# Kernel study: the mix for K moved from the end of a loop step into the next step, with new instruction orders on every engine

**Profile.** The page is one execution under the profiler, slowest core; times in us unless marked ns, Lnnn a source line. Parts: engine busy times, 40 slices in busy tenths (PEclk is TensorE's granted clock), DMA queues, the critical chain, the costliest instruction groups (busy, mean ns, idle before and its releaser), DMA issues.

```text
span 909.5 us, 12174 instructions
## 1 busy us (share of the span) xinstructions
PE 870.9 (96%) x3712; PEld 690.5 (76%) x3712; DVE 760.3 (84%) x1411; ACT 543.2 (60%) x871; POOL 284.9 (31%) x486
## 2 busy tenths in 40 slices
PE   4999999999999999999999999999999999999996
PEld 3778777778777787877878777787877877778885
DVE  5998797987979879797987979879798887978673
ACT  4487554846557484564856548474565855648552
POOL 3544314134131333224134131332224233241214
PEclk9999999999999999999999999999999999999999
DMA  9014334153342524335143441524325143331002
GB/s 334 1 48 93 46 86 101 46 101 66 64 92 58 106 67 91 47 76 106 49 95 54 82 92 53 106 72 74 65 71 106 54 92 47 83 57 47 1 1 92
DMA packets 254999, 68.74 MB, mean 76 GB/s; under 512 B 237440, under 2 KB 237440, under 8 KB 254464
## 3 DMA queue, kind: packets, MB, share of 16 engines
q1 hardware_dynamic: 254976, 68.46, 33.6%
HBM read 22.29 MB, written 16.78 MB: 43 GB/s over the span
## 4 chain that ended last, share of the span: by engine, by line
PE 26%; DVE 26%; ACT 13%; SPq 12%; issue 9%; DVEq 7%; POOL 3%; DMA 3%; ACTq 0%; POOLq 0%
SPq L191 12%; DVEq L851 7%; PE kr L284 4%; PE kr L285 4%; PE kr L286 4%; PE av L284 4%; PE av L286 4%; DVE x L974 4%; PE av L285 4%; ACT mix_hi L588 3%; ACT mixf L583 3%; DVE x L963 3%; DMA x1T<-x1n 3%; DVE mixf L947 2%; DVE mix_lo L951 2%
## 5 line engine op out<-in xcount | busy, mean ns | idle before, releaser
L1319 POOL TENSOR_TENSOR smalls<-smalls 128x2 f32<-128x2 f32 (+2 forms) x118 | 45.5, 386 | 436.0 <-DVE smalls L852 435.7
L947 DVE SCALAR_TENSOR_TENSOR mixf<-x1T,vecs,mixf 128x512 f32<-128x512 f32 x128 | 90.3, 746 | 57.5 <-ACT mixf L583 57.4
L850 DVE BATCH_NORM_STATS2 smalls<-x 128x6 f32<-128x512 f32 x192 | 129.5, 674 | 4.4 <-DMA x<-in_x_dram 4.3
L583 ACT ACTIVATE mixf<-x1T,smalls 128x512 f32<-128x512 f32 x128 | 87.0, 718 | 59.6 <-DMA x1T<-x1n 59.3
L1372 POOL TENSOR_TENSOR x<-x,sig 128x512 f32<-128x512 f32 x60 | 76.7, 1300 | 142.0 <-ACT sig L529 142.0
L284 PE MATMUL kr<-wr_hi,mix_hi 128*128 128x512 f32 x240 | 96.1, 401 | 14.1 <-DVE mix_lo L951 14.1
L1321 POOL TENSOR_TENSOR smalls<-smalls 128x2 f32<-128x2 f32 (+2 forms) x118 | 103.7, 879 | 9.2
L284 PE MATMUL kr<-mix_hi,wk_hi 128*128 128x512 f32 x256 | 102.3, 400 | 2.2 <-issue 1.2
L284 PE MATMUL av<-wv_hi,ka_hi 128*128 128x512 f32 x256 | 102.5, 400 | 0.3
L284 PE MATMUL av<-wd_hi,xT_hi 128*128 128x512 f32 x256 | 101.2, 395 | 0.0
L285 PE MATMUL kr<-mix_lo,wk_hi 128*128 128x512 f32 x256 | 101.1, 395 | 0.0
(11 more groups left out here) (130 smaller groups left out, 1898.6 us busy)
## 6 DMA issues: line engine op xcount, KB each, us to landing
x<-in_x_dram SPq DMA_DIRECT2D x15, 1024.0 KB, 5.4
out_dram<-x SPq DMA_DIRECT2D x15, 1024.0 KB, 4.3
xTs<-xn SPq DMA_DIRECT2D x224, 64.0 KB, 2.3
x1T<-x1n SPq DMA_DIRECT2D x224, 64.0 KB, 2.3
x<-in_x_dram SPq DMA_DIRECT2D x4, 256.0 KB, 4.3
x<-in_w_d_dram SPq DMA_DIRECT2D x1, 1024.0 KB, 9.3
x<-in_w_k_dram SPq DMA_DIRECT2D x1, 1024.0 KB, 11.3
xTs<-in_w_v_dram SPq DMA_DIRECT2D x1, 1024.0 KB, 13.5
```

Source lines behind the costliest of these rows:

```text
L583: nc.scalar.mul(mixf[:, c, 1:].rearrange("p (b k) -> p b k", b=TB), x1T[:, :, c, :], (nmu_r if for_r else nmu_k)[:, c:c + 1]).then_inc(pre ...
L850: v.bn_stats(stats[:, kind, tb % 2, :], in_ap).then_inc(bn[kind], 1)
L947: v.scalar_tensor_tensor(mixed, x1T[:, :, c, :], mu, mixed, ALU.mult, ALU.add).then_inc(mixf_done, 1)
```

**Starting point.**

| | us |
|---|---|
| median of 3 runs (910.06 to 911.8) | 911.21 |
| the profiled execution | 911.25 |
| its span, first to last instruction | 909.5 |
| PE busy in the span | 870.9 (96%) |
| DVE busy | 760.3 (84%) |
| ACT busy | 543.2 (60%) |
| POOL busy | 284.9 (31%) |

**Computes.**

```python
delta = softplus(xn @ Wdelta + bdelta);  a_log = delta * -softplus(A)      # xn = layernorm(x)
b_bar = delta * (xn @ Wb + bb)
cum   = clip(cumsum(a_log, time), -20, 20)
h     = exp(cum) * cumsum(b_bar * exp(-shifted(cum)), time)
x1    = x + layernorm(h @ Wc + bc + xn @ Wd + bd)
x1n   = layernorm(x1);  prev = x1n one time step earlier
xr    = mu_r * x1n + (1 - mu_r) * prev;  xk = mu_k * x1n + (1 - mu_k) * prev
r     = sigmoid(xr @ W_r.T);  k = square(relu(xk @ W_k.T))
y     = x1 + layernorm(r * (k @ W_v.T))
```

**Change tried.** K's mix of tile u (`mix_col0`, four `scale_prev`, four `mix`, four `mix_round`, four `mix_lo_part`) no longer ends step u, but stands in step t = u + 1: on DVE behind `softplus_clamp` and `decay_sum`, on ACT behind `softplus_exp_log`. On PE, K's first product stands behind three `att_x` instead of two, and one `att_x` instead of two lies between K and R. The other orders are laid out anew: `u4_block(t - 2, 3)` goes behind K's first relu on ACT, `xn_block` goes ahead of it, `x1_shift` and the last two `k_lo` go forward on DVE. At the start the loads are sorted anew: three blocks of x come first, then Wdelta, Wb, the fourth block and the small vectors; Wk moves to the end of the loads. No instruction is added or removed. The diff of `step()` and of the loads; `first()` and `last()` have the same kind of edits on all engines and are left out:

```diff
@@ SP first()
                 load_block(0)
-                load_weight(1)
-                load_vectors()
                 load_block(1)
                 load_block(2)
                 load_weight(0)
+                load_weight(1)
                 load_block(3)
+                load_vectors()
                 load_x(1, 0)
                 load_weight(2)
-                load_weight(6)
+                load_weight(4)
+                load_weight(5)
                 load_weight(3)
                 load_weight(8)
-                load_weight(4)
                 load_weight(7)
-                load_weight(5)
+                load_weight(6)
@@ PE step()
                 proj_z(t)
-                proj_b(t)
                 att_x(t, 0)
                 att_x(t, 1)
+                proj_b(t)
+                att_x(t, 2)
                 k_product(u, 0)
                 k_product(u, 1)
                 k_product(u, 2)
                 k_product(u, 3)
-                att_x(t, 2)
                 att_h(t, 0)
                 att_h(t, 1)
+                att_x(t, 3)
                 att_h(t, 2)
-                att_x(t, 3)
                 att_h(t, 3)
@@ ACT first(), its beginning
                 weight_hi(0, 0)
+                xn_block(0, 0, 0)
                 weight_hi(1, 0)
-                xn_block(0, 0, 0)
                 xn_block(0, 0, 1)
@@ ACT step()
+                load_exp_log()
+                u4_block(t - 2, 2)
+                softplus_exp_log(t)
+                scale_prev(u, 0, 0)
+                scale_prev(u, 0, 1)
+                scale_prev(u, 0, 2)
+                scale_prev(u, 0, 3)
+                mix_round(u, 0, 0)
+                mix_round(u, 0, 1)
+                xn_block(t + 1, 1 - par, 0)
+                mix_round(u, 0, 2)
+                mix_round(u, 0, 3)
+                xn_block(t + 1, 1 - par, 1)
                 scale_prev(u, 1, 0)
-                load_exp_log()
+                xn_block(t + 1, 1 - par, 2)
+                decay(t)
+                xn_block(t + 1, 1 - par, 3)
                 scale_prev(u, 1, 1)
-                u4_block(t - 2, 2)
+                k_relu(u, 0)
+                k_hi(u, 0)
                 u4_block(t - 2, 3)
-                softplus_exp_log(t)
                 scale_prev(u, 1, 2)
                 scale_prev(u, 1, 3)
-                k_relu(u, 0)
-                k_hi(u, 0)
+                k_relu(u, 1)
                 k_square(u, 0)
-                xn_block(t + 1, 1 - par, 0)
-                xn_block(t + 1, 1 - par, 1)
-                k_relu(u, 1)
                 k_hi(u, 1)
-                decay(t)
-                xn_block(t + 1, 1 - par, 2)
                 k_relu(u, 2)
                 k_square(u, 1)
-                xn_block(t + 1, 1 - par, 3)
+                k_hi(u, 2)
+                k_square(u, 2)
                 k_relu(u, 3)
                 mix_round(u, 1, 0)
-                k_hi(u, 2)
+                k_hi(u, 3)
                 mix_round(u, 1, 1)
                 mix_round(u, 1, 2)
                 mix_round(u, 1, 3)
...
                 u4_block(u, 0)
                 u4_block(u, 1)
-                scale_prev(t, 0, 0)
-                scale_prev(t, 0, 1)
-                scale_prev(t, 0, 2)
-                mix_round(t, 0, 0)
-                scale_prev(t, 0, 3)
-                mix_round(t, 0, 1)
-                mix_round(t, 0, 2)
-                mix_round(t, 0, 3)
@@ DVE step()
-                softplus_clamp(t)
+                mix_col0(u, 1 - par, 0)
                 ln1_stats(t + 1, 1 - par, j + par, 0)
                 ln1_stats(t + 1, 1 - par, j + par, 1)
+                softplus_clamp(t)
                 ln1_stats(t + 1, 1 - par, j + par, 2)
                 ln1_stats(t + 1, 1 - par, j + par, 3)
                 decay_sum(t, par)
+                mix(u, 0, 0)
+                mix(u, 0, 1)
+                mix(u, 0, 2)
+                mix(u, 0, 3)
+                mix_lo_part(u, 0, 0)
+                mix_lo_part(u, 0, 1)
+                mix_lo_part(u, 0, 2)
+                mix_lo_part(u, 0, 3)
+                decay_steps(t)
+                input_term(t)
                 mix_col0(u, 1 - par, 1)
-                decay_steps(t)
+                mix(u, 1, 0)
+                recurrence(t, par)
+                mix(u, 1, 1)
+                turn_xn(t + 1)
                 k_lo(u, 0)
-                input_term(t)
-                mix(u, 1, 0)
-                mix(u, 1, 1)
                 mix(u, 1, 2)
-                recurrence(t, par)
-                mix(u, 1, 3)
                 state_split(t, par)
                 k_lo(u, 1)
-                turn_xn(t + 1)
+                mix(u, 1, 3)
                 att_sum(t, par, j, 0)
                 mix_lo_part(u, 1, 0)
+                att_stats(t, par, 0)
                 mix_lo_part(u, 1, 1)
+                mix_lo_part(u, 1, 2)
+                mix_lo_part(u, 1, 3)
                 att_sum(t, par, j, 1)
-                mix_lo_part(u, 1, 2)
...
-                mix_col0(t, par, 0)
-                k_lo(u, 2)
-                k_lo(u, 3)
                 xT_lo_block(t + 1, 0)
                 turn_x1n(t, 0)
-                turn_x1n(t, 1)
                 gate(u, 0)
                 xT_lo_block(t + 1, 1)
+                turn_x1n(t, 1)
                 gate_stats(u, 0)
...
                 xT_lo_block(t + 1, 3)
                 gate(u, 3)
                 gate_stats(u, 3)
-                mix(t, 0, 0)
-                mix(t, 0, 1)
-                mix(t, 0, 2)
-                mix_lo_part(t, 0, 0)
-                mix(t, 0, 3)
-                mix_lo_part(t, 0, 1)
-                mix_lo_part(t, 0, 2)
-                mix_lo_part(t, 0, 3)
@@ POOL step()
                 y_scales(t - 2, par, 1)
                 y_add(t - 2, par, 2)
+                scales(0, 0, TB, 4 * t + 8, t + 5)
                 y_add(t - 2, par, 3)
-                scales(0, 0, TB, 4 * t + 8, t + 5)
```

More of the change, by code:

```diff
@@ L466, in last @@
                 k_product(NT - 2, 2)
+                att_h(NT - 1, 0)
                 k_product(NT - 2, 3)
-                att_h(NT - 1, 0)
-                att_x(NT - 1, 2)
                 att_h(NT - 1, 1)
+                att_h(NT - 1, 2)
                 att_x(NT - 1, 3)
-                att_h(NT - 1, 2)
                 att_h(NT - 1, 3)
@@ L661, in first @@
                 mix_round(0, 0, 2)
+                decay(1)
+                mix_round(0, 0, 3)
                 scale_prev(0, 1, 0)
[L663 to L665 removed]
+                weight_hi(7, 2)
                 scale_prev(0, 1, 1)
+                scale_prev(0, 1, 2)
+                weight_hi(7, 3)
                 k_relu(0, 0)
[L668 removed]
+                scale_prev(0, 1, 3)
                 k_hi(0, 0)
[L670 removed]
+                k_relu(0, 1)
                 k_square(0, 0)
+                k_hi(0, 1)
                 xn_block(2, 0, 0)
[L673 to L675 removed]
+                k_square(0, 1)
                 xn_block(2, 0, 1)
[L677 to L679 removed]
                 k_relu(0, 2)
                 k_hi(0, 2)
+                xn_block(2, 0, 2)
+                k_square(0, 2)
                 k_relu(0, 3)
@@ L686, in first @@
                 mix_round(0, 1, 3)
+                weight_hi(8, 2)
+                xn_block(2, 0, 3)
                 k_hi(0, 3)
-                k_square(0, 2)
+                weight_hi(8, 3)
                 sigmoid(0, 0)
+                sigmoid(0, 1)
+                sigmoid(0, 2)
                 k_square(0, 3)
-                sigmoid(0, 1)
                 x1n_block(1, 1, 0)
-                sigmoid(0, 2)
+                sigmoid(0, 3)
                 x1n_block(1, 1, 1)
@@ L1069, in first @@
                 att_stats(0, 0, 1)
+                xT_lo_block(1, 2)
                 att_stats(0, 0, 2)
-                xT_lo_block(1, 1)
                 att_add(0, 0, 0)
+                att_sum(0, 0, 0, 3)
+                xT_lo_block(1, 3)
+                att_stats(0, 0, 3)
                 att_add(0, 0, 1)
-                xT_lo_block(1, 2)
-                xT_lo_block(1, 3)
-                att_sum(0, 0, 0, 3)
                 x1_stats(0, 0, 0)
-                att_stats(0, 0, 3)
                 x1_stats(0, 0, 1)
-                softplus_clamp(1)
                 att_add(0, 0, 2)
                 att_add(0, 0, 3)
+                softplus_clamp(1)
                 x1_stats(0, 0, 2)
@@ L1085, in first @@
                 decay_sum(1, 1)
+                x1_shift(0, 0)
                 decay_steps(1)
                 ln1_stats(2, 0, 1, 0)
-                ln1_stats(2, 0, 1, 1)
-                input_term(1)
                 mix(0, 0, 0)
@@ L1104, in first @@
                 mix(0, 1, 1)
-                x1_shift(0, 0)
                 mix(0, 1, 2)
                 mix(0, 1, 3)
+                k_lo(0, 0)
                 att_sum(1, 1, 0, 0)
@@ L1110, in first @@
                 att_stats(1, 1, 0)
+                k_lo(0, 1)
                 att_stats(1, 1, 1)
-                k_lo(0, 0)
```

(17 more changed lines are left out.)

249 lines of the change are left out of this document (124 added, 125 removed).

**Effect.** New time over old: 0.9731, so faster.

The changed kernel takes 886.49 us (885.91 to 887.78), the kernel before beside it 911.46 us (910.06 to 911.8): a ratio of 0.9731, 95% interval 0.9716 to 0.9747, so 25 us or 2.7% faster. The forecast was 886. The profiled execution took 886.24 us, with 884.4 of span.

What follows compares the result with a forecast made beforehand. PE was taken as the bound, losing 1.84 us a loop step, 1.29 of it waiting at R. From 911.25, 22.6 for the loop and 2.8 for the start gave 885.85, so 886; main case 882 to 891, 8-in-10 range 881 to 899.

Steps and rivals of the forecast that it cites:

- The bound: PE in the loop: 228 matmuls without loss take 53.05 us a step, against 54.89 on average before.
- R's wait: PE's wait at R's first matmul for R's last `mix_lo`, 1.29 us in the step read; predicted to vanish.
- The loop: Steps 2 to 14: predicted gain 13 x (54.89 - 53.05 - 0.1) = 22.6 us.
- The floor: Length of a loop step without any PE loss, worked out as 11.11 + 180 x 0.233 = 53.05 us.
- The restart at K: PE's restart at K's first matmul in each loop step, charged at 0.1 us because cover was about 0.1.
- K may start at T+13.6: DVE's work through K's mix sums to 13.6 us after T, the step's first `proj_z` matmul; PE comes at T+13.9.
- each 0.1 us costs 1.3 us in all: If K's mix loses its cover, every 0.1 us of lateness per step adds 1.3 us in total.
- The hidden waits: Softplus ends T+5.8, x1T lands T+6.4, store leaves T+20.2 and lands T+24.5, 1.5 us before `att_sum`: all covered.
- The start: New load order and lists before the loop: 2.8 us gained at the first K product, `proj_z(0)` at 13.5 to 15.
- The last stage: `last()`, bound by PE before and after: 96.7 us left at 0 gain, between -0.5 and 0.5.
- the rival that makes PE stand for over 2 us, the store's: Late-landing store blocks `att_sum` on DVE, so R waits 3.0 us a step: 925 us, slower; chance 0.08.
- K's rival: K waits instead of R, as POOL's SBUF work slows DVE's K mix by 0.9 us a step: 898; chance 0.14.

Runs made afterwards that it cites:

- the version without DVE's branch: Changed kernel with the loop over steps 2 to 13 written out as straight code on DVE alone: 884.71 us, ratio 0.9713.
- the eight with the same start: Eight traces having the changed kernel's start, its own and those of seven other runs; step 2 begins at 94.56 to 97.81 in them.
- a late store: Changed kernel with `u4_block(t - 2, 3)` moved behind `k_hi(u, 1)` on ACT, so `y_add` and the store leave later: 924.12 us, ratio 1.0152.
- one extra instruction ahead of K's mix: Changed kernel with one unread `bn_stats` on DVE ahead of `decay_sum` in each loop step: 894.35 us.
- K's order: Changed kernel with only PE's loop-step order put back, K's product again behind two `att_x`: 937.82 us, ratio 1.0299.
- four extra instructions on DVE: Changed kernel with four unread `bn_stats` on DVE ahead of `decay_sum` in each step: 928.84 us, ratio 1.0201.
- the run with the early statistics: Changed kernel with block 0 of the next tile's `ln1_stats` moved to the end of the step before, ahead of the first gate: 906.93 us, ratio 0.9959.
- TensorE's late order alone: Kernel before with only PE's loop-step order changed, K's product one block of x Wd later: 916.37 us, ratio 1.0056.
- the mix moved alone: Kernel before with K's mix moved into the next step, PE's new order and the changed `last()`, other lists old: 929.92 us, ratio 1.0208.

**Why the prediction held, and where it was off.**

**The bound** was read rightly: PE was to be at its limit once R's wait went, and a step without loss is 52.93 us (the version without DVE's branch), against 53.05 worked out. R's wait is gone, and R's mix is done 0.5 us ahead of the early weight fetch, as worked out.

**The loop**: 22.42 us against 22.6, but two terms of that sum were off and cancelled, which was luck. The floor was 0.12 us a step too high (1.6 us in all). The restart at K, charged at 0.1, was too small: a step loses 0.24 against that floor (691.19 / 13 - 52.93), nearly all of it at K, 1.8 us in all over the charge. The step of the prediction that failed is "K may start at T+13.6": it added only rows of work and left out DVE's stand at the loop's branch, so in the steps behind it K's mix ends at T+14.1, past T+13.9. The rows alone were short by 0.3 us as well: in the step without a branch K's mix ends at T+13.86 (377.17, T = 363.31), which costs the 0.07 there. Removing DVE's branch made the loop 1.73 us shorter. That "each 0.1 us costs 1.3 us in all" once the cover is gone held: 0.6 us gave 7.9.

**The hidden waits** were a little later than worked out, all within their cover: ln ends at T+6.4 instead of T+5.8 (`decay_sum` came at T+6.7); x1T is used at T+6.65 instead of T+6.4; the store leaves at T+20.9 instead of T+20.2 and lands 4.5 us after its issue (median), 0.8 us ahead of `att_sum` instead of 1.5.

**The start** was sized too high: 2.8 worked out at the first K product, which moved from 60.04 to 57.90, 2.14. That is one pair of traces, and step 2's start alone spreads over 3.3 us in the eight with the same start, so the size of this miss is not settled. `proj_z(0)` at 14.91 lies at the late end of 13.5 to 15. **The last stage** gained 0.5 where 0 was taken, the edge of its bounds.

**The rivals.** That K waits is what happens for 0.3 us in every second step, by the branch and not by POOL's hold on SBUF: the `y_add` ahead of K's mix ended at 315.92, the next one began at 329.39, and K's mix ran from 319.02 to 324.16, so they never met, and the price of such a meeting in K's mix was not measured. What did meet, in this step, was a short scale on POOL and DVE's first scan: POOL's L1327 took 0.62 us from 318.24 instead of 0.20 in the kernel before, to the end of the scan (317.59 + 1.28), so there POOL paid and not DVE. The store's wait is real once the store leaves 3.4 us later (T+24.3). The price of a wait, however, was undersized in the rival that makes PE stand for over 2 us, the store's: its 925 is a sum of waits alone, and with a late store five falls of the clock, about 1.6 us each, came on top. The 898 of K's rival, 0.9 us a step, is not touched by this: with one extra instruction ahead of K's mix the first K matmul came 0.8 to 1.1 us behind its neighbour in the steps behind the first, at a clock of 1.00.

**What to carry to other kernels.**

When a change fills an engine's list, look for what the old gaps had hidden, the loop's branch among it: it stands in the waits as idle time that nothing releases, and the cure can be as small as writing out the loop on that one engine. In front of work with a deadline every instruction counts in full, while the same 0.6 us one place later was free. A stand of TensorE of 2 to 3 us in each step can cost more than its length, so its price is best taken from a run that has one.

**What the runs showed of the hardware.**

What is seen of a loop branch on VectorE is 0.31 us, behind 1.6 us of queued work: from the last gate's aggregate to the first `ln1_stats` there are 0.83 us across the branch (311.74 to 312.57) and 0.52 in straight code (255.87 to 256.39 in the version with DVE's loop written out). The Trainium skill, "Advanced Engine Details and Errata", section "Control Flow Timing", gives about 51 ns for a branch that is always taken and 108 ns for one that compares; an estimate from both, 0.16 us, is half of what was seen here, and the measurement decides. "Runtime: NRT & Kernel Launch" of the Trainium skill, section "Instruction fetch mechanics", says that a branch to code that is not at hand makes the engine fetch it before it goes on, and that unrolled code is preferred for that: DVE's straight code fits this (1.8 us less; the same on every engine gave 0.3), though no trace here shows a fetch.

Behind TensorE's stands the granted clock fell to 1.2 GHz in some steps and not in others, for about 3.5 us in the stretch shown, and between steps with the same stand this made 1.6 us. It was seen with four causes of the stand: K's order, the store, four extra instructions on DVE, and once, in the run with the early statistics, 5.4 us ahead of `proj_z` (0.95 in that step). In the first three of these runs the first matmul behind the stand came 2.17 to 3.94 us after its neighbour in the steps in which the clock fell, and up to 3.23 us in steps that stayed at 1.00. In the kernels before and after, in TensorE's late order alone and in the mix moved alone no distance in the steps 2 to 14 is over 1.9 us, and these steps read 1.00.
